# A new order of one iteration: half of the FFN around the row-maximum transposes, the denominators behind the next score units, compact key and value buffers

**Trace summary.** The page is one execution under the profiler, slowest core; times in us unless marked ns, Lnnn a source line. Parts: engine busy times, 40 slices in busy tenths (PEclk is TensorE's granted clock), DMA queues, the critical chain, the costliest instruction groups (busy, mean ns, idle before and its releaser), DMA issues.

```text
span 3628.4 us, 161866 instructions
## 1 busy us (share of the span) xinstructions
PE 3057.8 (84%) x67516; PEld 2011.5 (55%) x67516; DVE 2606.6 (72%) x9159; ACT 1679.1 (46%) x1969; POOL 1335.2 (37%) x2047
## 2 busy tenths in 40 slices
PE   4798888889889888888888888888988988975699
PEld 1656655655555565565565665565565566553233
DVE  3877777786786787786787777778678778754544
ACT  3445454454454464554454545445445445435222
POOL 3424434533533532542542443353353354230000
PEclk8899999998999999999899999999889999987899
DMA  2101101110100100110110110110010010020000
GB/s 78 27 18 39 29 18 38 37 30 18 39 28 19 40 27 19 38 30 17 38 29 17 39 35 13 36 38 29 18 39 28 19 40 29 18 77 12 3 9 12
DMA packets 91118, 105.93 MB, mean 29 GB/s; under 512 B 64880, under 2 KB 68208, under 8 KB 90400
## 3 DMA queue, kind: packets, MB, share of 16 engines
q1 hardware_dynamic: 86944, 82.95, 8.2%
q10 hardware_dynamic: 3456, 12.58, 0.9%
HBM read 53.53 MB, written 29.36 MB: 23 GB/s over the span
## 4 chain that ended last, share of the span: by engine, by line
PE 63%; DVE 16%; issue 11%; ACT 9%; DMA 1%; SPq 0%; DVEq 0%; ACTq 0%
PE acc L648 23%; PE ring L606 15%; PE acc L557 5%; DVE red L1026 5%; PE ring L574 4%; ACT score L847 3%; PE acc L563 3%; DVE score L1075 2%; PE acc L738 2%; PE ring L727 2%; PE ring L728 2%; DVE q_t L1026 1%; PE red L668 1%; DVE res L928 1%; PE ring L622 1%
## 5 line engine op out<-in xcount | busy, mean ns | idle before, releaser
L648 PE MATMUL acc<-score,diag 32*32 32x128 f32 (+6 forms) x37440 | 939.4, 254 | 199.3 <-issue 167.9
L648 PEld LDWEIGHTS acc<-score,diag 32*32 32x32 f32 x37440 | 817.0, 137 | 348.3 <-issue 313.6
L606 PE MATMUL ring<-k_t,diag 32*32 32x64 f32 (+5 forms) x26688 | 900.1, 288 | 117.4 <-ACT score L847 63.6
L1026 DVE TENSOR_TENSOR red<-red,score 128x32 f32<-128x32 f32 (+5 forms) x2520 | 759.8, 301 | 265.1 <-ACT score L847 204.1
L1264 POOL TENSOR_TENSOR q_t<-q_t,score 128x64 f32<-128x64 f32 (+4 forms) x1728 | 860.5, 498 | 135.5 <-POOL q_t L1264 0.2
L606 PEld LDWEIGHTS ring<-k_t,diag 32*32 32x32 f32 x26688 | 630.1, 136 | 452.3 <-issue 391.5
L847 ACT ACTIVATE score<-ring 128x1024 f32<-128x1024 f32 (+3 forms) x456 | 419.7, 937 | 564.3 <-PE ring L606 564.3
L1075 DVE TENSOR_TENSOR score<-red,score 128x64 f32<-128x64 f32 (+6 forms) x3312 | 655.0, 273 | 0.8
L865 ACT ACTIVATE score<-score 128x1024 f32<-128x1024 f32 (+3 forms) x456 | 420.1, 967 | 93.2 <-DVE score L1075 92.6
L1239 POOL TENSOR_TENSOR n_t<-n_t 128x512 f32<-128x512 f32 x240 | 293.9, 1224 | 455.9 <-DMA v_scratch<-n_t 438.9
L1093 DVE TENSOR_TENSOR red<-red,score 128x64 f32<-128x64 f32 (+5 forms) x1536 | 387.3, 252 | 57.0 <-ACT score L865 1.8
(11 more groups left out here) (186 smaller groups left out, 2674.8 us busy)
## 6 DMA issues: line engine op xcount, KB each, us to landing
wb_s<-in_wb SPq DMA_DIRECT2D x24, 581.0 KB, 5.6
h_in<-h_scratch SPq DMA_DIRECT2D x24, 512.0 KB, 5.5
diag<-gl SPq DMA_DIRECT2D x768, 16.0 KB
v_scratch<-n_t SPq DMA_DIRECT2D x24, 512.0 KB, 4.4
diag<-v_scratch SPq DMA_DIRECT2D x768, 16.0 KB
h_scratch<-att ACTq DMA_DIRECT2D x24, 512.0 KB, 6.2
wa_s<-in_wa SPq DMA_DIRECT2D x24, 193.5 KB, 5.8
score<-in_x_t SPq DMA_DIRECT2D x8, 512.0 KB, 6.1
```

The lines of the kernel that those rows point to most:

```text
L606: last = mm(view_block(dst[p, c:c + n], rs), diag[p, KEYS_AT[jh], p, jr], view_queries(k_t[p, :], rs), start=True, stop=True)
L648: last = mm(view_queries(acc[p, :], rs), diag[p, VALS_AT[jh], p, jr], view_block(score[p, col + off:col + off + n], rs), start=(j == 0), s ...
L1026: V.tensor_tensor(r, r, s, ALU.max).then_inc(s_max, 1)
```

**Timings so far.**

- time, median of 3 runs: 3646.55 us (3635.96 to 3648.09)
- the profiled execution: 3630.26 us, span 3628.4 us
- TensorE matmul busy: 3057.8 us (84%), 67,516 instructions
- VectorE / ScalarE / GpSimd busy: 2606.6 (72%) / 1679.1 (46%) / 1335.2 us (37%)
- mean granted TensorE clock: 0.919
- value products (L648) / score products (L606), busy: 939.4 / 900.1 us

**Task.**

```python
scores = jnp.einsum('bhqd,bhkd->bhqk', q, k) * scale
scores = scores * smask            # 1 where (i & j) == 0, else the score is 0 (not -inf)
a = jax.nn.softmax(scores, axis=-1)
att = jnp.einsum('bhqk,bhkd->bhqd', a, v)
att = att.transpose(0, 2, 1, 3).reshape(Bx, Sx, Dx) @ wo + bo_
h = _ln(h + att, g1, be1)
ff = jax.nn.gelu(h @ w1 + b1_, approximate=False) @ w2 + b2_
h = _ln(h + ff, g2, be2)
```

**Patch.**

- The value buffer and the key buffer become one compact tensor: 32 columns of blocks a buffer instead of 128 x 64 in three places, loaded with 16 DMAs each instead of 32. The projections for the next iteration go to buffers of their own, in the order values, keys, queries, after units 8, 11 and 14 of the value products.
- The steps of the tail come some score units later. Of the FFN, the second half (`up10`, `up11`, `down1`) leaves the score stage and stands before, between and behind the transposes of the row maxima, and `mean2` behind it; `add_ffn1` follows the lifting of the maxima on VectorE. `centre2`, `square2` and `var2` move into the stage of the value products.
- The third transpose of the maxima (for `exp(-m)`) goes; the exponential reads `red`. The floor on the maxima and their spreading become one instruction.
- The denominators' product by token, their reciprocal and the normalising of `att` move from the end of an iteration behind score units 0 and 2 of the next.
- GpSimd's last subset-sum step no longer waits for the last score unit; it writes `ct`.
- The residual is loaded by DMA instead of copied by ScalarE.

```diff
-        diag = sb("diag", [128, 3, 128, BLOCKS // 2])
+        big = sb("big", [128, 24 * SEQ])
+        kd = big[:, 0:4 * SEQ].rearrange("p (m j) -> p m j", j=BLOCKS)
+        vd = big[:, 4 * SEQ:8 * SEQ].rearrange("p (m j) -> p m j", j=BLOCKS)
+        keys, vt, ct, qry = (big[:, (8 + i) * SEQ:(9 + i) * SEQ] for i in range(4))
...
-        SPREAD_AFTER = 0
-        PE_SLOT = {1: ["project0"], 3: ["mean0"], 5: ["var0"], 9: ["up00"], 11: ["up01"], 12: ["down0"], 13: ["up10"],
-                   14: ["up11"]}
-        DVE_SLOT = {1: ["add_att"], 3: ["centre0"], 5: ["norm0"], 12: ["add_ffn0"]}
-        ACT_SLOT = {3: ["square0"], 5: ["log0", "rstd0"], 6: ["affine0"], 9: ["gelu00"], 11: ["gelu01"],
-                    13: ["gelu10"], 14: ["gelu11"]}
+        LOW_READ, HIGH_READ = ([sum(q <= u for q, *_ in part) if any(q == u for q, *_ in part) else 0
+                                for u in range(SUNITS)] for part in (LOWP, HIGHP))
+        DEN_AFTER, SPREAD_AFTER = 0, 2
+        REC_AFTER, NORM_ATT_AFTER = 0, 2
+        PE_SLOT = {4: ["project0"], 6: ["mean0"], 8: ["var0"], 11: ["up00"], 13: ["up01"], 15: ["down0"]}
+        DVE_SLOT = {4: ["add_att"], 6: ["centre0"], 8: ["norm0"], 16: ["add_ffn0"]}
+        ACT_SLOT = {6: ["square0"], 8: ["log0", "rstd0"], 9: ["affine0"], 12: ["gelu00"], 14: ["gelu01"]}
+        ACT_LATE = ("gelu10", "gelu11")
+        PE_LATE = ("up10", "up11", "down1", "mean2")
         MASK_AFTER = 13
-        RSTD_AFTER, NORM_AFTER, AFFINE_AFTER, RES_AFTER = 5, 7, 7, 8
-        K_AFTER, QV_AFTER, KEV_AFTER = 8, 14, 12
+        CENTRE_AFTER, SQUARE_AFTER, VAR_AFTER, RSTD_AFTER, NORM_AFTER, AFFINE_AFTER = 1, 3, 3, 5, 8, 8
+        ETOK_AFTER = 2
+        V_AFTER, K_AFTER, Q_AFTER = 8, 11, 14
+        VEV_AFTER, KEV_AFTER, QEV_AFTER = 9, 12, 15
...
+        DOWN_BANKS = (acc[:, 0:HALF], ring[:, 1, HALF:UNIT])
...
+            def load_input(i, ahead=0):
+                it = i + ahead
+                sp.wait_ge(s_hst, ONE + it * 16 + 16)
+                sp.sem_inc(s_past, 1)
+                sp.dma_start(wa_s[:], wa[ahead:][bass.ds(i, 1)].rearrange("a p n -> p (a n)")).then_inc(s_wa, 16)
+                sp.dma_start(h_in[:], h_dram[ahead:][bass.ds(i, 1)].rearrange("a p n -> p (a n)")).then_inc(s_h, 16)
+            def load_tail(it):
+                sp.wait_ge(s_lnorm, it * ITER_LN + PRE_LN)
+                sp.sem_inc(s_past, 1)
+                sp.dma_start(res[:], h_dram[bass.ds(it, 1)].rearrange("a p n -> p (a n)")).then_inc(s_res, 16)
+                sp.wait_ge(s_lout, ONE + it * ITER_LN + PRE_LN)
+                sp.sem_inc(s_past, 1)
+                sp.dma_start(wb_s[:], wb[bass.ds(it, 1)].rearrange("a p n -> p (a n)")).then_inc(s_wb, 16)
+            def load_attention(it):
+                sp.wait_ge(s_vev, ONE + it + 1)
+                sp.sem_inc(s_past, 1)
+                sp.dma_start(v_dram, vt).then_inc(s_vst, 16)
+                sp.wait_ge(s_kev, it + 1)
+                sp.sem_inc(s_past, 1)
+                sp.wait_ge(s_full, ONE + it * SUNITS)
+                for h in range(HEADS):
+                    p = slice(h * HD, (h + 1) * HD)
+                    sp.dma_start(kd[p, h % 4 * LO:(h % 4 + 1) * LO, :],
+                                 keys[p].rearrange("p (l j) -> p l j", l=LO)).then_inc(s_kx, 16)
+                sp.wait_ge(s_pv, ONE + it)
+                sp.sem_inc(s_past, 1)
+                sp.wait_ge(s_vst, it * 16 + 16)
+                for h in range(HEADS):
+                    sp.dma_start(vd[h * LO:(h + 1) * LO, h % 4 * HD:(h % 4 + 1) * HD, :],
+                                 v_dram[h * HD:(h + 1) * HD, :].rearrange("d (l j) -> l d j", l=LO))\
+                        .then_inc(s_vx, 16)
+            load_input(0)
+            sp.wait_ge(s_zero, 2)
+            load_attention(0)
+            with sp.Fori(0, ITERS - 1) as it:
+                sp.wait_ge(s_qev, it + 1)
+                load_input(it, ahead=1)
+                load_tail(it)
+                sp.wait_ge(s_vx, it * 256 + 256)
+                sp.sem_inc(s_past, 1)
+                load_attention(it + 1)
+            load_tail(ITERS - 1)
...
+            def den_by_token(i):
+                pe.wait_ge(s_den, i * len(LOWP) + len(LOWP))
+                pe.wait_ge(s_dend, i * (len(HIGHP) + 1) + len(HIGHP) + 1)
+                pe.wait_ge(s_fin, ONE + i * 2 + 1)
+                for c, cols in enumerate(TILE_COLS):
+                    last = mm(acc[:, c * HEADS:(c + 1) * HEADS], q_t[:, cols], sel[:], start=True, stop=True)
+                last.then_inc(s_dtok, 1)
...
                     if with_tail:
+                        if u == DEN_AFTER:
+                            den_by_token(it - 1)
                         if u == SPREAD_AFTER:
                             spread(it - 1)
                         for step in PE_SLOT.get(u, ()):
                             tail(it - 1, step)
+                pe.wait_ge(s_free, ONE + it * SUNITS + SUNITS)
                 if with_tail:
-                    tail(it - 1, "down1")
-                pe.wait_ge(s_free, ONE + it * SUNITS + SUNITS)
+                    tail(it - 1, PE_LATE[0])
                 pe.wait_ge(s_max, it * MAX_STEPS + MAX_STEPS)
                 for cols in TILE_COLS:
                     last = nc.tensor.transpose(ring[:, 0, cols], q_t[:, cols], ident[:])
                 last.then_inc(s_rtr, 1)
                 if with_tail:
-                    tail(it - 1, "mean2")
-                pe.wait_ge(s_m, it * 4 + 4)
+                    tail(it - 1, PE_LATE[1])
+                pe.wait_ge(s_m, it * M_STEPS + M_STEPS)
                 for cols in TILE_COLS:
                     last = nc.tensor.transpose(red[:, cols], q_t[:, cols], ident[:])
                 last.then_inc(s_mb, 1)
-                for cols in TILE_COLS:
-                    last = nc.tensor.transpose(ring[:, 0, cols], q_t[:, cols], ident[:])
-                last.then_inc(s_mbe, 1)
                 if with_tail:
-                    tail(it - 1, "var2")
-                pe.wait_ge(s_vx0, it * 256 + 256)
+                    for step in PE_LATE[2:]:
+                        tail(it - 1, step)
...
+                    if with_tail and u == VAR_AFTER:
+                        tail(it - 1, "var2")
...
+                    if with_next and u == V_AFTER:
                         if with_tail:
                             pe.wait_ge(s_lnorm, it * ITER_LN + PRE_LN)
                         project(it + 1, "v", ring[:, 1, :])
-                pe.wait_ge(s_den, it * len(LOWP) + len(LOWP))
-                pe.wait_ge(s_dend, it * (len(HIGHP) + 1) + len(HIGHP) + 1)
-                for c, cols in enumerate(TILE_COLS):
-                    last = mm(red[:, c * HEADS:(c + 1) * HEADS], q_t[:, cols], sel[:], start=True, stop=True)
-                last.then_inc(s_dtok, 1)
-            project(0, "k", ring[:, 0, :])
-            pe.wait_ge(s_kev, 1)
+                    if with_next and u == K_AFTER:
+                        pe.wait_ge(s_vev, ONE + it + 2)
+                        project(it + 1, "k", ring[:, 1, :])
+                    if with_next and u == Q_AFTER:
+                        pe.wait_ge(s_kev, it + 2)
+                        project(it + 1, "q", ring[:, 1, :])
...
+                    for step in ACT_LATE:
+                        tail(it - 1, step)
+                act.wait_ge(s_m, it * M_STEPS + M_STEPS)
+                A(e_tok[:], q_t[:].rearrange("p (g l) -> p g l", l=LO)[:, :, 0], ACT.Exp, scale=-1.0).then_inc(s_etok, 1)
+                act.wait_ge(s_b, it + 1)
+                if with_tail:
+                    act.wait_ge(s_fin, ONE + it * 2)
+                A(n_t[:], red[:], ACT.Exp, scale=-1.0).then_inc(s_e0, 1)
                 for u in range(SUNITS):
                     act.wait_ge(s_shift, it * SUNITS + u + 1)
                     for a, z in unit_spans(u):
                         last = A(score[:, u * UNIT + a:u * UNIT + z], score[:, u * UNIT + a:u * UNIT + z], ACT.Exp)
                     last.then_inc(s_exp, 1)
+                    if with_tail and u == SQUARE_AFTER:
+                        tail(it - 1, "square2")
...
+                    if with_next and u == VEV_AFTER:
+                        act.wait_ge(s_z, it * 11 + 11)
+                        evacuate(it + 1, "v")
                     if with_next and u == KEV_AFTER:
-                        if with_tail:
-                            act.wait_ge(s_w2, it * 2)
+                        act.wait_ge(s_kx, it * 256 + 256)
                         evacuate(it + 1, "k")
-                if with_next:
-                    act.wait_ge(s_ec, it + 1)
-                    evacuate(it + 1, "q")
-                    act.wait_ge(s_fin, ONE + it * 2 + 1)
-                    evacuate(it + 1, "v")
-            for name in ("k", "q", "v"):
-                evacuate(0, name)
+                    if with_next and u == QEV_AFTER:
+                        evacuate(it + 1, "q")
...
```

(113 more changed lines are left out.)

93 lines of the change are left out of this document (39 added, 54 removed).

**Predicted.** TensorE sets the pace in the score stage and value products, a serial chain between them. 3.6 + 2 - 3.8 - 1.9 = -0.1 us an iteration, plus about 1 us gained: 25 us over 23, so 3620 us, between 3540 and 3705.

**Effect.** Slower: a run takes 3.2% more time than it did.

The changed kernel takes 3759.93 us (median of 4 runs, 3750.53 to 3764.77), the kernel before beside it 3641.26 us (3632.12 to 3648.09): the ratio is 1.0325, 95% interval 1.0303 to 1.0347. The change makes the kernel slower by about 119 us, or 5 us in each of 23 repeats.

What follows compares the result with a forecast made beforehand.

Steps and rivals of the forecast that it cites:

- The clock's sign: Where TensorE is fed: a clock falling less, with fewer, larger loads beside the value products, gains about 1 us an iteration.
- The denominators' product only changes its place: Product moved from the iteration's end into the next score stage: the forecast sum gave this no cost or gain.
- The score stage should have lost 3.8 us: Score stage: two pairs of up-projection matmuls, 1.91 us each, are taken out, so 3.8 us less an iteration.
- 3.6 - 1.9 = 1.7 us: Chain before the value products: 3.6 us more as the shift waits for the half FFN's add, 1.9 less from a wait.
- VectorE's pause of 1.91 us: Among the last maxima, beside GpSimd's subtraction: that work is done earlier, so this wait leaves the chain, 1.9 us less.
- the way to the other side: Up-projections at low clock, first units stalled on later exponentials: 3 us an iteration on balance, 3710 us; slower overall 0.33.
- The 18.3 us: Serial chain from the last score unit's end to the first value product: copy, maximum, transposes, shift and exponential.
- 2 us more were forecast: Value products: the variance moves in as four matmuls of the same size, about 2 us more an iteration.

**Why the forecast failed.**

The prediction said 3620 us, slightly faster; the kernel took 3759.93 us, 3.25% more than before.

**Main cause: where the code lies.** The prediction's sum had no term for it. The change altered the amount of TensorE code ahead of its loop and inside it. The loop's first instruction came to lie so close to the end of a 16 KB instruction load that only five score products follow it before the next load, which begins only once they run. So each iteration idled 3.7 us for the jump, ran five products, stopped for 1.6 us, and spent 13.6 us of the stage's first 20 at a granted clock of 0.5 (1.2 GHz), instead of 3.9. In the loop's first pass, where the same instructions are entered without a jump, the idle was 0.15 us, there was no stop, and the clock was low for 3.4 us. With 22 idle semaphore instructions put ahead of the loop, which run once and only move the code behind them, the stop was gone, the score stage took 60.8 instead of 65.2 us, and the kernel 3672.7 instead of 3759.9 us: ratio 1.0051 instead of 1.0325 to the kernel before beside it, or some five sixths of the loss. With 40 of them the score stage gained as much, but the value products lost it (53.7 instead of 50.1 us), and the ratio was 1.0326. The Trainium skill, "Runtime: NRT & Kernel Launch", section "Instruction fetch mechanics", says that instructions are fetched in 16 KiB blocks in sequence, and that a jump out of the window waits for the target's block; the packets of 16,384 bytes in this trace and the two iterations without a jump (0.15 and 0.93 us of idle, no stop) agree. It calls the cost of crossing a block's bound mostly hidden; here it wasn't, right behind a jump.

**The clock's sign was wrong.** The prediction counted about 1 us an iteration as gained, for a clock that falls less and for fewer loads. Over the score stage the granted clock fell from 0.941 to 0.877 on average. What that costs is seen inside the run with 22 idle instructions, where the same code met both: 8 iterations had 3.3 us at half clock and a score stage of 57.9 us, 8 others 12.2 us and 62.9 us. By that price, 0.57 us for each us, the 9.7 us more at half clock cost an estimated 5 us, which is most of the score stage's loss. The prediction had looked for the idle time in the chain between the stages, and not at the jump at the end of the iteration.

**"The denominators' product only changes its place" was not safe, but it is the smaller part.** The prediction put this move at nothing. At the end it had stood ahead of the jump, with 2.1 us of idle behind it; without it the idle was 3.7 us, so the end only fell from 3.9 to 3.6 us, while among the first units the product ran at half clock (3.6 instead of 1.96 us). Moved two units later, it gave back 17 us (ratio 1.0256). With the denominators back at the end, in the bank that the kernel before used, the kernel took 3651.6 us (ratio 1.0040, 1.0023 to 1.0057), but that edit also moves the loop's first instruction, and the run with 22 idle instructions alone (1.0051, 1.0028 to 1.0075) is not clearly worse.

**The score stage should have lost 3.8 us and gained 6.1.** Taking the two up-projections out did help: with the half FFN put back the score stage rose by 2.4 us. And where the stop was gone and the clock low for only 3.3 us, the stage took 57.9 us against 59.1 before, although the denominators' product of 2 us had come in. That was buried under the loss at the stage's start.

**The chain was mis-sized: 3.6 - 1.9 = 1.7 us forecast, 3.0 measured.** Both mechanisms are in the trace: the down-projection stands there with 3.45 us, and VectorE's pause of 1.91 us is gone. Behind the first transpose the chain grew by 3.3 us, near the 3.6 forecast; ahead of it, it fell by 0.3 us instead of 1.9. What was missed is that the first up-projection waits for VectorE's add of the first half, on the same bank (76.9 us in all), and then runs at a low clock ahead of the transposes. With the half FFN back in the score stage the chain took 15.0 instead of 19.3 us and the kernel 43 us less (3717.4 us); with the denominators back at the end in both runs, 22 us less (3629.4 instead of 3651.6 us). So the half FFN around the transposes is a loss with either place of the denominators, the second largest. It is the way to the other side that the prediction had put at 3 us an iteration and 3710 us; it came, at 1 to 2 us an iteration, and was not the main part. The 18.3 us that the prediction gave for the whole chain start at a copy (1568.90) and not at the end of the last score product (1571.15): it was 16.3 us on average.

**The value products fell by 2.6 us where 2 us more were forecast.** The variance did go there (1.9 us), but the waits for "issue" fell from 167.9 to 58.6 us. That isn't a merit of fewer loads alone: with 40 idle instructions ahead of the loop the same products took 53.7 us, with 22, 50.5 us. Which bound meets which load is not shown. Part of the gain went into waits for exponentials, which rose from 30.1 to 97.8 us; the half FFN is not their cause, since with it back in the score stage they were 125.5 us.

**The late key loads were not the cause.** The chain of waits names them at the end of the iteration, and they land 0.5 us after the last value product (1562.40 and 1561.94). Later value loads changed nothing (3758.0 us). With the 22 idle instructions the keys were there by the end of the last value product in 10 of the 21 heads behind a jump, and the idle in these was still 3.6 to 4.2 us.

Left open: why the clock stays low for 3 us in some iterations and 10 to 13 us in others without the stop, and how the rest of 0.5% splits between the half FFN, the denominators and the value products' bounds. The code of the kernel before was not moved, so what its own place is worth is not known either.

**What to carry to other kernels.**

Where an engine's instructions are loaded again in every pass of a loop, look at what stands behind the jump: a stop labelled "issue" after a few instructions, at the same place in every iteration and absent in the loop's first pass, is the code's place and not the change's logic. Move the loop's head by a few idle instructions before judging an edit that changes code size, and compare more than one shift, since the other bounds move with it. Keep work that can run across the jump at the end of the body, and don't put a step between transposes before its bank's last reader has run.

**What the runs showed of the hardware.**

- 22 instructions that run once took the ratio to the kernel before from 1.0325 to 1.0051; 40 of them left it at 1.0326, since the value products lost 3.6 us an iteration and the score stage won 4.4.
- Behind the jump one load of 16,384 bytes came ahead of the first product; the next began 0.4 to 0.9 us after that product had started in three iterations of the changed kernel, and 0.37 us after it in one of the kernel before. So a target near a block's end pays twice; the kernel before had no stop there.
- A stop of 1.6 us soon after 3.7 us of idle went with 13.6 us at half clock; the same head without the stop, with 8.4 us. TensorE's records fill both stretches from 1570 to 1578 us of the changed kernel (4.00 of 4.00 us), and the granted clock stayed at 0.50.
